# An adaLN block in float32 on one core: batched first norms, weights picked by predicated copies, and norms 2 and 3 scaled in one step

## The chip, the cores and the metric

The kernel runs on 1 core of one Trainium2 chip. The metric is the device time of one execution in microseconds, as the median of 3 runs: 206.32 us before the change (205.95 to 206.65).

## What is computed

The input x is 4 batches of 1024 rows of 128 numbers, all in float32. Cut to what matters:

```python
mod = (silu(c) @ wmod).reshape(4, 6, 1, 128)          # sa, ca, ga, sb, cb, gb per batch
ga = (2 * (ga >= 0) - 1) * maximum(abs(ga), 0.25)     # gb alike
h = layernorm(x) * (1 + ca) + sa                      # norm 1
q, k, v = h @ Wq.T + bq, h @ Wk.T + bk, h @ Wv.T + bv # 16 heads of 8
q, k = elu(q) + 1, elu(k) + 1
ctx = (q @ (k^T v)) / (q . (sum of k + 1e-6))         # linear attention, per head
hs = ctx @ Wd.T + bd + h
x = x + ga * (layernorm(hs, 1e-12) * gamma + beta)    # norm 2
h = layernorm(x) * (1 + cb) + sb                      # norm 3
h = butterfly(h @ W_exp + b_exp, up_weights)          # 9 stages on 512
h = butterfly(gelu(h + up_bias), down_weights)
x = x + gb * (h @ W_con + b_con + down_bias)
```

A butterfly is linear, so the kernel folds both into 128x512 matrices: stages 0 and 1 as small mixes, stages 2 to 8 as a product of chosen weights (`r_up`, `r_dn`).

## The kernel before

The 4096 rows are 32 tiles of 128, in 8 groups of 4 tiles; groups 2b and 2b+1 belong to batch b. Everything stays in SBUF. Each engine has one queue, written out by hand; the order of the calls in the block of an engine is the order of the work, and semaphores join the engines. An engine that waits holds all that stands behind it.

**Attention half.** For each group g: VectorE takes statistics of x (`stats1`, L750), GpSimd makes scale and offset of norm 1 (`scale1`, L408: epsilon, power, product, offset), ScalarE writes the norm (`norm1`, L593), TensorE transposes it (`transposes1`, L964), ScalarE saves that (`save_n1T`), TensorE multiplies by the batch's q and k weights (`qk_product`, L972), ScalarE forms the exponentials (`exps`, L606), and VectorE the maximum (`phi`, L768). `sums` (L984) adds up k^T n; `kv_products`, `save_kv`, `m_product` and `save_m` make the batch's 128x128 attention matrix. Then, per group: GpSimd multiplies q by the sum of k (`divisor`, L396, into `qz`), VectorE adds up per head, takes the reciprocal and divides (`divide`, L790, into `qn`), TensorE transposes (`q_transposes`), ScalarE saves (`save_qT`), TensorE multiplies (`attention`, L1027), and VectorE adds the residual and takes statistics (`attention_out`, L802). GpSimd's `scale2` (L419) makes scale and offset of norm 2, ScalarE writes it (`norm2`, L631), GpSimd multiplies by the gate row (`gated`, L403), VectorE adds it to x and takes statistics (`residual`, L818), and GpSimd's `scale3` (L429) and ScalarE's `norm3` (L639) do norm 3. GpSimd also multiplies the first norms by gamma (`scale_r`, L383) and adds beta's row to x (`add_beta`, L389).

**FFN half.** TensorE transposes norm 3 (`transposes3`), ScalarE saves it with shift and scale (`save_h3T`), `up` (L1043), `gelu` (L655) and `down` (L1055) follow, four chunks each, and VectorE's `final` adds the result. The down weights are per batch (`gate_w_down`, L439). A loop over i = 0 to 7, in each engine's block, interleaves FFN group i with norms 2 and 3 of group i+2 and the divisor of group i+4: one pass is called a turn. GpSimd's turn is

```python
if i + 2 < GROUPS: scale2(i + 2)
if i + 4 < GROUPS: divisor(i + 4)
if i + 3 < GROUPS: scale_r(i + 3)
if i + 2 < GROUPS: gated(i + 2)
if i + 3 < GROUPS: add_beta(i + 3)
if i + 2 < GROUPS: scale3(i + 2)
```

**Weights and gates.** VectorE sums 7 columns of bits of the partition number, GpSimd spreads them to a mask and its complement (L500 to L506), and each butterfly set is selected by two products and a sum over 1016 columns: the down set on GpSimd (L513 to L524), the up set on VectorE (L882 to L898). `product` (L288) then multiplies stage by stage. Nineteen small operations on GpSimd (L455 to L482) make the gate rows from `mrow`; they go through DRAM and come back spread over 128 partitions (`rep`). The first mix of the up weights is `f1`, the second `f2` (L905 to L931); the down weights are mixed on GpSimd (L544 to L562), called the mix below.

## Time and profile before

| | |
|---|---|
| median of 3 runs | 206.32 us |
| the profiled execution | 206.73 us, its span 204.9 us |
| GpSimd busy | 122.3 us (60%), 196 instructions |
| TensorE matmul busy | 136.3 us (67%), 705 instructions |
| ScalarE busy | 96.9 us (47%), 200 instructions |
| VectorE busy | 96.0 us (47%), 315 instructions |
| mean granted TensorE clock | 0.883 |

The span is the time from the first to the last instruction that the profile sees; the execution's own time has 1.8 us more around it. Busy shares are averages over halves with different limits, so they say little; the chain of waits says what each stretch waits for.

### The profile page before, as it was taken

To read this page: it belongs to the slowest core of one execution; us is meant where nothing else is said; L and a number is where in the kernel's file an instruction comes from. 1 tells how busy PE (TensorE), PEld (TensorE's weight loads), DVE (VectorE), ACT (ScalarE), POOL (GpSimd) and SP (SyncE) were. 2 spreads that over 40 slices of the span, in tenths; PEclk is the share of its full clock that TensorE was granted. 3 is DMA by queue.
4 is the path that set the end of the run, shared out by engine and by line. 5 is a ranking of instruction groups with operands and counts; after the bars stand their busy time and mean duration, and the time that the engine had idled before them with its cause. 6 is when DMAs were issued, how large, how long until landed. Compare 5 with 4: busy or idle time off the path is not lost.

```text
span 204.9 us, 2400 instructions
## 1 busy us (share of the span) xinstructions
PE 136.3 (67%) x705; PEld 102.6 (50%) x705; DVE 96.0 (47%) x315; ACT 96.9 (47%) x200; POOL 122.3 (60%) x196
## 2 busy tenths in 40 slices
PE   0118870477422963769185867979798779897993
PEld 0025460456312753659085437655484646564773
DVE  4036324014716699980541805819394584532011
ACT  2023651555840645352627425571918466475630
POOL 4053498899996009609058996895959695833000
PEclk9999996589985695885858896999999999999999
DMA  4659251600000000000000000010101001101011
GB/s 129 223 167 265 87 175 48 198 10 2 3 0 0 0 0 3 0 0 0 0 2 0 0 3 0 0 51 0 51 5 51 2 2 54 51 0 51 0 54 51
DMA packets 7472, 8.90 MB, mean 43 GB/s; under 512 B 2439, under 2 KB 3999, under 8 KB 7459
## 3 DMA queue, kind: packets, MB, share of 16 engines
q1 hardware_dynamic: 6731, 8.16, 12.3%
q10 hardware_dynamic: 728, 0.59, 0.9%
q8 instruction: 6, 0.10, 0.2%
q14 instruction: 7, 0.06, 0.1%
HBM read 6.64 MB, written 2.11 MB: 43 GB/s over the span
## 4 chain that ended last, share of the span: by engine, by line
POOL 48%; DVE 22%; PE 14%; issue 11%; ACT 3%; POOLq 0%
DVE x L822 5%; POOL nh L405 4%; POOL rs L434 4%; PE bank L1070 4%; POOL rs L413 3%; POOL rs L424 3%; PE bank L980 3%; POOL qz L400 3%; DVE bn L825 3%; POOL w_down_g L440 3%; POOL n L387 2%; PE bank L1052 2%; DVE f L923 2%; POOL n L296 2%; DVE qk L773 2%
## 5 line engine op out<-in xcount | busy, mean ns | idle before, releaser
L1070 PEld LDWEIGHTS bank<-w_down_g,act 128*128 128x128 f32 x256 | 32.0, 196 | 6.6 <-issue 6.6
L1070 PE MATMUL bank<-w_down_g,act 128*128 128x128 f32 x256 | 34.0, 283 | 0.0
L1052 PE MATMUL bank<-h3T,w_up 128*128 128x512 f32 x64 | 32.1, 606 | 0.5 <-ACT h3T L652 0.5
L822 DVE TENSOR_TENSOR x<-nh,x 128x512 f32<-128x512 f32 x8 | 10.8, 1350 | 32.4 <-POOL nh L405 32.4
L644 ACT ACTIVATE n<-x,nb,rs 128x128 f32<-128x128 f32 x32 | 13.2, 483 | 26.8 <-POOL nb L437 26.8
L773 DVE TENSOR_TENSOR qk<-e,bank 128x512 f32<-128x512 f32 x16 | 10.2, 681 | 30.5 <-ACT e L616 30.5
L660 ACT ACTIVATE act<-bank,b_up 128x512 f32<-128x512 f32 x32 | 20.9, 675 | 6.6 <-PE bank L1052 6.5
L969 PE MATMUL bank<-ident,n 128*128 128x128 f32 x32 | 7.5, 378 | 20.4 <-ACT n L597 20.3
L980 PE MATMUL bank<-wp,hT 128*128 128x256 f32 x64 | 21.0, 463 | 0.0
L611 ACT ACTIVATE e<-bank,one 128x512 f32<-128x512 f32 x16 | 11.0, 687 | 19.4 <-PE bank L980 19.3
L597 ACT ACTIVATE n<-x,nb,rs 128x128 f32<-128x128 f32 x28 | 11.6, 483 | 16.1 <-POOL nb L417 16.1
L969 PEld LDWEIGHTS bank<-ident,n 128*128 128x128 f32 x32 | 5.0, 194 | 23.6 <-ACT n L597 23.6
L635 ACT ACTIVATE nh<-hs,nb,rs 128x128 f32<-128x128 f32 x32 | 13.1, 483 | 6.6 <-POOL nb L427 6.6
L1024 PE MATMUL bank<-ident,qn 128*128 128x128 f32 x32 | 5.7, 304 | 15.7 <-DVE qn L798 15.7
L1032 PEld LDWEIGHTS bank<-m_mat,qT 128*128 128x128 f32 x64 | 9.9, 232 | 10.5 <-ACT qT L629 10.3
L980 PEld LDWEIGHTS bank<-wp,hT 128*128 128x128 f32 x64 | 14.2, 245 | 1.7
L1032 PE MATMUL bank<-m_mat,qT 128*128 128x128 f32 x64 | 11.0, 326 | 6.2 <-ACT qT L629 6.2
L1024 PEld LDWEIGHTS bank<-ident,qn 128*128 128x128 f32 x32 | 3.7, 150 | 20.8 <-DVE qn L798 20.8
L432 POOL TENSOR_SCALAR ve<-mv 128x4 f32<-128x4 f32 x8 | 1.8, 225 | 19.7 <-DVE mv L830 19.7
L1052 PEld LDWEIGHTS bank<-h3T,w_up 128*128 128x128 f32 x64 | 10.9, 201 | 5.3 <-issue 4.4
L835 DVE TENSOR_TENSOR x<-bank,x 128x512 f32<-128x512 f32 x8 | 5.5, 686 | 15.9 <-PE bank L1070 15.9
L411 POOL TENSOR_SCALAR ve<-mv 128x4 f32<-128x4 f32 x8 | 1.8, 230 | 17.2 <-DVE mv L758 16.8
(150 smaller groups left out, 302.8 us busy)
## 6 DMA issues: line engine op xcount, KB each, us to landing
x<-L_attn_input_tensor_dram SPq DMA_DIRECT2D x8, 256.0 KB, 8.1
out_dram<-x SPq DMA_DIRECT2D x8, 256.0 KB, 2.0
...
```

The source lines that it names most:

```text
L597: ins = sc_e.activation(n1[:, s, :], x[:, s, :], ACT.Identity, bias=nb1[:, s:s + 1], scale=rs1[:, s:s + 1])
L611: sc_e.activation(e[:, i % 4, :], bank[2 + i % 3][:, :], ACT.Relu, bias=one[:, :], scale=-1.0).then_inc(below_done, 1)
L635: ins = sc_e.activation(nh[:, g % 2, t, :], hs[:, g % 2, t, :], ACT.Identity, bias=nb2[:, g % 2, t:t + 1], scale=rs2[:, g % 2, t:t + 1])
L644: ins = sc_e.activation(n3[:, g % 2, t, :], x[:, 4 * g + t, :], ACT.Identity, bias=nb3[:, g % 2, t:t + 1], scale=rs3[:, g % 2, t:t + 1])
L660: sc_e.activation(act[:, g % 2, c, :], bank[2 + u % 3][:, :], ACT.Gelu, bias=b_up[:, c:c + 1]).then_inc(gelu_done, 1)
L773: dve.tensor_tensor(qk[:, s:s + 2, :].rearrange("p t d -> p (t d)"), e[:, i % 4, :], bank[2 + i % 3][:, :], ALU.max).then_inc(phi_done, 1)
L822: dve.tensor_tensor(tiles(x, g), nh[:, k, :, :], tiles(x, g), ALU.add).then_inc(x1_done, 1)
L969: ins = pe.transpose(to[:, t * P:(t + 1) * P], n1[:, 4 * g + t, :], ident[:, :])
L980: ins = pe.matmul(bank[2 + i % 3][:, t * 2 * D:(t + 1) * 2 * D], hT[:, g % 2, at:at + P], wp[:, b, 0:2 * D], start=True, stop=True)
L1032: ins = pe.matmul(bank[5][:, t * P:(t + 1) * P], qT[:, g % 2, t * P:(t + 1) * P], m_mat[:, g // 2, :], start=True, stop=True)
L1052: pe.matmul(bank[2 + u % 3][:, :], w_up[:, c, :], h3T[:, g % 2, :], start=True, stop=True).then_inc(up_mm, 1)
L1070: ins = pe.matmul(bank[6 + g % 2][:, t * P:(t + 1) * P], act[:, g % 2, c, t * P:(t + 1) * P], w_down_g[:, g // 2, c, :], start=False, stop ...
```

## The change

- **Norm 1.** `stats1` and `scale1` run over five batches of groups, `FIRST`: 0, 1, 2 and 3, 4 and 5, 6 and 7. The epsilon is added by VectorE. Group 0's scale stands ahead of `b_rep` in GpSimd's queue. All of x is loaded ahead of the weights.
- **Weights.** Stages 2, 7 and 8 are loaded shifted by one number in half of the partitions, so that the wanted number of each pair lies first. For stages 3 to 6 a `copy_predicated` on VectorE (`choose`) writes the second number over the first where a bit is set. Masks, complements and selection products go.
- **Gate rows** are made on VectorE, in 15 operations and casts, with one of them now made by ScalarE (`1 + ca` row).
- **Norms 2 and 3.** VectorE adds the epsilons of norm 2 of group n and norm 3 of group n-1 in one operation (`variances(n)`), and GpSimd makes both scales in one sequence on 8 columns (`scale23(n)`).
- **Exponentials** of both halves of a group in one instruction.
- **The order.** Attention work of group g runs one group earlier relative to the FFN; the loops are written anew. `residual(n)` now stands behind the attention output of group n+1.

```diff
+FIRST = ((0, 1), (1, 2), (2, 4), (4, 6), (6, 8))
@@ sync
+                load(2, 0, [[16, 64], [1, 2], [1, 15]])
+                for t in CHOOSE:
+                    load(t, 0, [[4 * 2 ** t, 2 ** (8 - t)], [0, 2 ** (t - 1)], [1, 4 * 2 ** t]])
+                for lo in range(2):
+                    load(7, lo, [[1, 2], [0, 32], [1, 511]])
+                load(8, 0, [[1, 2], [0, 64], [1, 1023]])
@@ gpsimd
+            def scale23(n):
+                k = n % 2
+                s = slice(0 if n < GROUPS else TILES, 2 * TILES if n > 0 else TILES)
+                pool.wait_ge(ve_done, n + 1)
+                used(pool, n3_done, n - 2)
+                pool.tensor_tensor(rs[:, k, s], ve[:, k, s], power[:, s], ALU.pow).then_inc(rs_done, 1)
+                pool.tensor_scalar(nm[:, k, s], mv[:, k, s, 0], -1.0, None, ALU.mult).then_inc(rs_done, 1)
+                pool.wait_ge(rs_done, 2 * n + 2)
+                pool.tensor_tensor(nb[:, k, s], nm[:, k, s], rs[:, k, s], ALU.mult).then_inc(ln_scale, 1)
...
             for i in range(GROUPS):
-                if i + 2 < GROUPS:
-                    scale2(i + 2)
-                if i + 4 < GROUPS:
-                    divisor(i + 4)
-                if i + 3 < GROUPS:
-                    scale_r(i + 3)
-                if i + 2 < GROUPS:
-                    gated(i + 2)
+                if i + 3 <= GROUPS:
+                    scale23(i + 3)
+                if i + 3 < GROUPS:
+                    gated(i + 3)
+                if i + 5 < GROUPS:
+                    divisor(i + 5)
+                if i + 4 < GROUPS:
+                    scale_r(i + 4)
                 if i + 3 < GROUPS:
                     add_beta(i + 3)
-                if i + 2 < GROUPS:
-                    scale3(i + 2)
@@ scalar
             def norm3(g):
-                sc_e.wait_ge(ln3_scale, g + 1)
+                k = (g + 1) % 2
+                sc_e.wait_ge(ln_scale, g + 2)
@@ vector
+            def choose(i):
+                dve.wait_ge(raw_in[i], RAW)
+                if i == 1:
+                    dve.wait_ge(bits_ready, len(CHOOSE))
+                for j, t in enumerate(CHOOSE):
+                    n = 4 * 2 ** t
+                    pair = raw[:, i, n:2 * n].rearrange("p (m i) -> p m i", i=2)
+                    dve.copy_predicated(pair[:, :, 0], bits[:, j:j + 1].bitcast(mybir.dt.int32).to_broadcast([P, n // 2]),
+                                        pair[:, :, 1]).then_inc(chosen_done, 1)
+            def variances(n):
+                k = n % 2
+                s = slice(0 if n < GROUPS else TILES, 2 * TILES if n > 0 else TILES)
+                if n == 0:
+                    dve.wait_ge(power_ready, 3)
+                dve.wait_ge(mv_done, min(2 * n + 1, 2 * GROUPS))
+                dve.tensor_tensor(ve[:, k, s], mv[:, k, s, 1], eps23[:, s], ALU.add).then_inc(ve_done, 1)
...
             for i in range(GROUPS):
+                if i + 3 < GROUPS:
+                    attention_out(i + 3)
                 if i + 2 < GROUPS:
-                    attention_out(i + 2)
-                if i + 3 < GROUPS:
-                    divide(i + 3)
+                    residual(i + 2)
+                    variances(i + 3)
                 if i > 0:
                     final(i - 1)
-                if i + 2 < GROUPS:
-                    residual(i + 2)
+                if i + 5 < GROUPS:
+                    divide(i + 5)
```

VectorE's queue in an FFN turn, before: the add of `residual` (L822), the attention output of the next group (L807), the division (L792 to L798), the FFN's final add (L835) and the next residual.

```order
L822 TENSOR_TENSOR x<-nh,x 128x512
L825 BN_STATS bn<-x 128x6 x4
L830 BN_AGGR mv<-bn 128x2 x4
L807 TENSOR_TENSOR hs<-bank,n 128x512
L811 BN_STATS bn<-hs 128x6 x4
L815 BN_AGGR mv<-bn 128x2 x4
L792 TENSOR_REDUCE den<-qz 128x64
L794 RECIPROCAL z<-den 128x64
L798 TENSOR_TENSOR qn<-qk,z 128x512
L835 TENSOR_TENSOR x<-bank,x 128x512
L822 TENSOR_TENSOR x<-nh,x 128x512
```

After, from one set of variances to the next:

```order
L807 TENSOR_TENSOR x<-bank,x 128x512
L756 TENSOR_REDUCE den<-qz 128x64
L758 RECIPROCAL z<-den 128x64
L762 TENSOR_TENSOR qn<-qk,z 128x512
L771 TENSOR_TENSOR hs<-bank,n 128x512
L775 BN_STATS bn<-hs 128x6 x4
L779 BN_AGGR mv<-bn 128x2 x4
L786 TENSOR_TENSOR x<-nh,x 128x512
L789 BN_STATS bn<-x 128x6 x4
L793 BN_AGGR mv<-bn 128x2 x4
L803 TENSOR_TENSOR ve<-mv,eps 128x8
```

The division (L756 to L762) of group n+2 now stands ahead of the attention output of n+1 (L771), the residual of n (L786) and the variances (L803).

GpSimd's queue in the same turn, before: `scale2` (L422 to L427), `divisor` (L400), `scale_r` (L387), `gated` (L405), `add_beta` (L394).

```order
L422 TENSOR_SCALAR ve<-mv 128x4
L424 TENSOR_TENSOR rs<-ve,power 128x4
L425 TENSOR_SCALAR nm<-mv 128x4
L427 TENSOR_TENSOR nb<-nm,rs 128x4
L400 TENSOR_TENSOR qz<-qk,ks_rep 128x512
L387 TENSOR_TENSOR n<-n,rep 128x512
L405 TENSOR_TENSOR nh<-nh,rep 128x512
L394 TENSOR_TENSOR x<-x,rep 128x512
```

After: `scale23` (L429 to L432), `gated` (L411), `divisor` (L406), `scale_r` (L395), `add_beta` (L400).

```order
L429 TENSOR_TENSOR rs<-ve,power 128x8
L430 TENSOR_SCALAR nm<-mv 128x8
L432 TENSOR_TENSOR nb<-nm,rs 128x8
L411 TENSOR_TENSOR nh<-nh,rep 128x512
L406 TENSOR_TENSOR qz<-qk,ks_rep 128x512
L395 TENSOR_TENSOR n<-n,rep 128x512
L400 TENSOR_TENSOR x<-x,rep 128x512
```

The divisor stood ahead of the gated product and was meant for the next turn's division; now it stands behind it, and the division that reads it belongs to the same turn.

TensorE's queue before the last group's qk product, after the change: `kv_products(2)`, `attention(2)`, the transposes of `qn` of group 3 (L1018), the small `b` product, then qk of group 7 (L974).

```order
L1002 MATMUL bank<-gT,ones_d 128x128
L1003 MATMUL bank<-gT,wp 128x128
L1026 MATMUL bank<-m_mat,qT 128x128 x4
L1018 MATMUL bank<-ident,qn 128x128 x4
L1174 MATMUL bank<-f,r_up 128x1 x4
L974 MATMUL bank<-wp,hT 128x256 x2
```

Before, the transposes of `qn` of group 3 stood in turn 0 of the FFN loop, behind every qk product.

## Rows read from the trace of the kernel before

**Rows 1.** The page, part 4: the chain that ended last, shares by engine.

```profile
POOL 48%; DVE 22%; PE 14%; issue 11%; ACT 3%; POOLq 0%
```

**Rows 2.** The page, part 2: clock granted to TensorE, 40 slices of 5.12 us.

```profile
PEclk9999996589985695885858896999999999999999
```

**Rows 3.** The timeline, GpSimd: start us, length us, line, operation, out<-in.

```profile
110.01 2.05 POOL L548 TENSOR_TENSOR q<-q,raw 128x512 f32<-128x512 f32 x2
...
116.95 1.61 POOL L440 TENSOR_TENSOR w_down_g<-w_down,rep 128x512 f32<-128x512 f32 x1
...
159.51 1.27 POOL L405 TENSOR_TENSOR nh<-nh,rep 128x512 f32<-128x512 f32 x1
...
163.96 0.23 POOL L432 TENSOR_SCALAR ve<-mv 128x4 f32<-128x4 f32 x1 [1.96 <-DVE mv L830]
...
170.35 1.26 POOL L405 TENSOR_TENSOR nh<-nh,rep 128x512 f32<-128x512 f32 x1 [1.10 <-ACT nh L635]
...
181.55 1.27 POOL L405 TENSOR_TENSOR nh<-nh,rep 128x512 f32<-128x512 f32 x1 [1.76 <-ACT nh L635]
184.96 0.23 POOL L432 TENSOR_SCALAR ve<-mv 128x4 f32<-128x4 f32 x1 [2.14 <-DVE mv L830]
185.27 1.04 POOL L434 TENSOR_TENSOR rs<-ve,power 128x4 f32<-128x4 f32 x1
```

**Rows 4.** The timeline, VectorE, attention half and FFN turns.

```profile
70.63 1.45 DVE L296 TENSOR_TENSOR n<-n,act 128x16 f32<-128x16 f32 x5
72.11 1.07 DVE L299 TENSOR_TENSOR r_up<-n,act 128x512 f32<-128x512 f32 x1
...
79.21 0.88 DVE L911 TENSOR_SCALAR f<-f,raw 128x129 f32<-128x129 f32 x4
80.13 1.14 DVE L916 SCALAR_TENSOR_TENSOR f<-f,raw 128x129 f32<-128x129 f32 x4
...
112.93 0.69 DVE L807 TENSOR_TENSOR hs<-bank,n 128x512 f32<-128x512 f32 x1 [1.66 <-PE bank L1032]
...
114.86 0.65 DVE L792 TENSOR_REDUCE den<-qz 128x64 f32<-128x512 f32 x1
...
116.14 1.28 DVE L798 TENSOR_TENSOR qn<-qk,z 128x512 f32<-128x512 f32 x1
...
143.75 0.69 DVE L798 TENSOR_TENSOR qn<-qk,z 128x512 f32<-128x512 f32 x1
...
182.86 0.69 DVE L822 TENSOR_TENSOR x<-nh,x 128x512 f32<-128x512 f32 x1 [5.20 <-POOL nh L405]
```

**Rows 5.** The timeline, ScalarE: exponentials, table load, last norm.

```profile
44.56 1.14 ACT L616 ACTIVATE e<-e 128x512 f32<-128x512 f32 x2
...
51.81 1.14 ACT L616 ACTIVATE e<-e 128x512 f32<-128x512 f32 x2
...
86.56 1.14 ACT L616 ACTIVATE e<-e 128x512 f32<-128x512 f32 x2
...
98.86 1.14 ACT L616 ACTIVATE e<-e 128x512 f32<-128x512 f32 x2
...
108.43 1.28 ACT L727 ACT_TABLE_LOAD   x1
...
186.94 1.65 ACT L644 ACTIVATE n<-x,nb,rs 128x128 f32<-128x128 f32 x4 [3.65 <-POOL nb L437]
```

**Rows 6.** The timeline, TensorE: transposes of group 7 and of the last norm.

```profile
79.94 1.11 PE L969 MATMUL bank<-ident,n 128*128 128x128 f32 x4 [3.78 <-ACT n L597]
...
188.64 0.65 PE L1040 MATMUL bank<-ident,n 128*128 128x128 f32 x4 [1.25 <-ACT n L644]
```

**Rows 7.** Groups by line, VectorE: statistics, a 384-column and a 4-column operation.

```profile
L754 DVE BATCH_NORM_STATS2 bn<-x 128x6 f32<-128x128 f32 x32 | 6.9, 278 | 0.9 <-DMA x<-L_attn_input_tensor_dram 0.9
...
L782 DVE TENSOR_TENSOR wp<-bank,b_rep 128x384 f32<-128x384 f32 x4 | 2.2, 552 | 1.3 <-PE bank L1001 1.3
...
L850 DVE TENSOR_SCALAR sa_d<-bank 128x4 f32<-128x4 f32 x1 | 0.2, 161 | 0.0
```

More of the change, by code:

```diff
@@ L203, in adaln_block_kernel @@
         d_ready = sem("d_ready")
-        sel_step = [sem(f"sel_step{i}") for i in range(2)]
+        bits_ready = sem("bits_ready")
+        chosen_done = sem("chosen_done")
         prod_step = [sem(f"prod_step{i}") for i in range(2)]
@@ L276, in used, with first_at @@
                 eng.wait_ge(s, value)
+        def first_at(g):
+            return [n for n, (lo, hi) in enumerate(FIRST) if lo <= g < hi][0]
         def per_tile(b, j):
@@ L317, in _ @@
                                                         ap=[[0, B], [1, D]])).then_inc(rows_in, 16)
+            for g in range(6, GROUPS):
+                load_x(g)
             sp.dma_start(w_raw[:, 3, :], Wd).then_inc(wd_in, 16)
@@ L612, in exps @@
                                     scale=-1.0).then_inc(below_done, 1)
[L613 to L616 removed]
+                k = 2 * g % 4
+                sc_e.wait_ge(below_done, 2 * g + 2)
+                sc_e.activation(e[:, k:k + 2, :], e[:, k:k + 2, :], ACT.Exp, scale=-1.0).then_inc(exp_done, 1)
             def save_g(b):
@@ L861, in _ @@
             stats1(2)
+            save_wp(1)
+            stats1(3)
             phi(0)
@@ L884, in _ @@
[L884 to L895 removed]
+            choose(0)
@@ L898, in _ @@
                 product(dve, 0, t, r_up).then_inc(r_up_ready if t == NS - 1 else prod_step[0], 1)
-            divide(1)
-            stats1(7)
-            phi(5)
-            attention_out(0)
+            save_kv(0)
+            phi(3)
             w0 = raw[:, 0, 0:8].rearrange("p (a o i) -> p a o i", a=2, o=2)
@@ L919, in _ @@
             ins.then_inc(mix_step, 1)
+            divide(0)
+            phi(4)
+            divide(1)
             dve.wait_ge(mix_step, 2)
@@ L931, in _ @@
             ins.then_inc(f2_ready, 1)
+            attention_out(0)
+            variances(0)
+            save_kv(1)
+            phi(5)
             divide(2)
+            attention_out(1)
+            residual(0)
+            variances(1)
             phi(6)
-            attention_out(1)
+            divide(3)
+            save_kv(2)
+            attention_out(2)
             phi(7)
-            residual(0)
-            save_kv(2)
+            residual(1)
+            variances(2)
             dve.wait_ge(tr_out, TR["b"] + 1)
@@ L1128, in _ @@
             kv_products(0)
+            transposes1(4)
             qk_product(3, 0)
+            pe.wait_ge(mask_step, 3)
+            m_product(0)
             sums(2)
             qk_product(3, 1)
-            pe.wait_ge(mask_step, 3)
-            m_product(0)
+            q_transposes(0)
             transposes1(5)
             qk_product(4, 0)
+            attention(0)
             sums(3)
             qk_product(4, 1)
-            q_transposes(0)
-            input_weights(3)
-            kv_products(1)
-            transposes1(6)
-            qk_product(5, 0)
-            pe.wait_ge(wp_ready, B)
-            attention(0)
-            m_product(1)
-            sums(4)
-            qk_product(5, 1)
-            q_transposes(1)
             pe.wait_ge(r_dn_ready, 1)
@@ L1155, in _ @@
             ins.then_inc(tr_mm, 1)
+            q_transposes(1)
+            kv_products(1)
+            transposes1(6)
+            pe.wait_ge(hs_done, 1)
+            pe.wait_ge(wcon_in, 16)
+            pe.wait_ge(tr_out, TR["d"] + 1)
+            for c in range(CH):
+                ins = pe.matmul(bank[5][:, c * P:(c + 1) * P], rT_dn[:, c, :], wcon_s[:, c, :], start=True, stop=True)
+            ins.then_inc(q0_mm, 1)
+            qk_product(5, 0)
+            m_product(1)
+            sums(4)
+            qk_product(5, 1)
+            pe.wait_ge(q0_ready, 1)
+            attention(1)
+            q_transposes(2)
             transposes1(7)
             qk_product(6, 0)
-            attention(1)
-            sums(5)
-            qk_product(6, 1)
-            q_transposes(2)
-            kv_products(2)
             pe.wait_ge(hs_done, 2)
@@ L1169, in _ @@
             ins.then_inc(wup_mm, 1)
+            sums(5)
+            qk_product(6, 1)
+            kv_products(2)
+            pe.wait_ge(wup_ready, 1)
+            attention(2)
+            q_transposes(3)
             to = bank_for("b")
@@ L1175, in _ @@
             qk_product(7, 0)
+            m_product(2)
             sums(6)
             qk_product(7, 1)
-            m_product(2)
-            pe.wait_ge(wup_ready, 1)
-            pe.wait_ge(wcon_in, 16)
-            pe.wait_ge(tr_out, TR["d"] + 1)
-            for c in range(CH):
-                ins = pe.matmul(bank[5][:, c * P:(c + 1) * P], rT_dn[:, c, :], wcon_s[:, c, :], start=True, stop=True)
-            ins.then_inc(q0_mm, 1)
+            attention(3)
             sums(7)
```

383 lines of the change are left out of this document (156 added, 227 removed).

## The prediction, made before the changed kernel ran

> **What bounds the kernel now.** I read the chain of waits first. GpSimd holds 48% of the chain that ended last, VectorE 22%, TensorE 14% [rows 1]. TensorE never leads for long: its granted clock stands at 5 to 9 tenths in the attention half, where it starves, and at 9 in the FFN turns from 125 us on [rows 2], where its queue still waits for the norms. So I read GpSimd's timeline in two FFN turns. From one gated product to the next there are 10.84 us (159.51 to 170.35), 12.3 where a `w_down_g` product lies between; all of it is GpSimd's own queue, but for 4.45 us from the start of the gated product until VectorE's residual and its statistics come back (163.96) [rows 3]. In the last turn, with no GpSimd work beside it, that same return took 3.41 us (181.55 to 184.96) [rows 3]: VectorE's add, 0.69 there [rows 4], waits for GpSimd when both read. Last I read ScalarE and TensorE for four marks: the exponentials of groups 2, 3 and 7 end at 45.70, 52.95 and 100.00 [rows 5], and the last norm's transposes start at 188.64 [rows 6]. After these TensorE runs a tail whose order the change leaves alone, so I count the change in that start.
>
> **The load it removes.** GpSimd loses the masks, the selections, the gate rows, sixteen epsilon additions for norms 2 and 3, and one scaling sequence of each pair. What remains is one power for both norms. On 4 columns it took 1.04 us (185.27) [rows 3]. An addition on 4 columns, the 184.96 row, took 0.23, so most of 1.04 is work per column and I price 8 columns at 0.23 + 2 x 0.81, about 1.88. The bounds are 1.04 (flat) and 2.08 (double). With the power at 1.88, from its start to ScalarE's norm are 1.67 (185.27 to 186.94) [rows 3, 5] + 0.84 = 2.5 us.
>
> **The new turn.** The order shows what the diff hides: in VectorE's queue the division of group n+2 now stands ahead of attention_out(n+1) and residual(n), and in GpSimd's queue the divisor that it waits for stands behind gated(n). Before, the divisor was issued one turn ahead. Let g be the start of gated(n); GpSimd's products take 1.27 [rows 3]. Divisor g+1.27 to 2.54; scale_r to 3.81; add_beta to 5.08. VectorE: reduce and reciprocal from 2.55, 1.28 long (114.86 to 116.14 is reduce, reciprocal and hops) to 3.83; then the product `qn`, 0.69 alone and 1.28 beside GpSimd [rows 4], which here runs beside add_beta: 5.1. Attention_out takes 1.93 (112.93 to 114.86) [rows 4]: 7.0. Residual with statistics, GpSimd now idle or done: 2.0 (the 3.41 less 1.31 of the gated product and hop, [rows 3, 4]): 9.0. The variances, moved to VectorE, 0.3 with hops (estimate from the 0.31 between 184.96 and 185.27). Power to norm 2.5: 11.8. Norm and hop 1.7 (186.94 row): **13.5**, and 12.9 if `qn` isn't held. I take 13.2 and have three such turns (n = 3, 4, 5): 39.6 us. From gated(6), without a divisor: scale_r 2.5, attention_out 4.5, residual 6.5, variances 6.8, power to norm 9.3, gated(7) 11.0. From gated(7): add_beta 2.55, residual beside `w_down_g`, so 1.04 longer (4.45 less 3.41), 5.6, variances 5.9, power of 4 columns to norm 7.6, norm and hop 9.3. Sum from gated(3) to the last transposes: 39.6 + 11.0 + 9.3 = 59.9. So GpSimd's shorter queue brings nothing here: it idles while VectorE divides.
>
> What of `qn` beside add_beta? The rows show 1.28 for 0.69 [rows 4]. The Trainium skill (SBUF — State Buffer, Who interferes with whom) says that a VectorE instruction with two SBUF inputs and a GpSimd instruction that reads SBUF exclude each other for a whole instruction, whoever starts first. By that rule `qn`, ready at g+3.83, would start only when add_beta ends at 5.08 and end at 5.8, 0.7 later in each of three turns, so the end would be 2 us above mine; by the row it is 5.1.
>
> **From the last exponential to gated(3).** Call E the end of group 7's exponential, before at 100.00. Table load 1.28 (moved ahead of the norms) and norm2(1) 1.7: gated(1) starts at E+3.0, and the down-weight mix behind it at 4.25, 6.94 long (110.01 to 116.95) [rows 3, 5]: 11.2. Power to norm2(2) 13.7, gated(2) 15.4, `w_down_g` and divisor(4) to 19.2. VectorE's division(4) 21.1, attention_out(3) 23.0, residual(2) 25.0, variances 25.3, power to norm 27.8, gated(3) E+29.6. Together the last transposes start at E + 29.6 + 59.9 = E + 89.5; before it was E + 88.6. The FFN half is a wash.
>
> **SyncE's queue.** The loads of groups 4 to 7 move ahead of the rows, `Wd` and both weight sets, and each set has nine loads for eight, two of them of half the partitions. I cost this at nothing: the early x loads feed statistics that VectorE reaches later than they landed before, VectorE asks for the first set at 35 and for the second near 43, and the rows' round trip through DRAM, which starts when VectorE has made them at some 31, ends near 42, when GpSimd has finished its products. If a set came later than 43, all that follows would move by as much.
>
> **The attention half.** The first steps gain: norm 1 of group 0 no longer waits behind `b_rep`, and the gate rows leave GpSimd, where the norm of group 3, and with it the transposes, waited. They do not gain all of it, since VectorE must first do 16 tiles of statistics ahead of phi(0), 8 tiles and some fifteen row operations ahead of phi(1) and save_wp(3), on which `Wd`'s transpose waits. I walk these (32 tiles' statistics have 0.28 each and a tile's aggregate some 0.09 more; a row operation is bounded by 0.15 and 0.55, [rows 7] have both ends, and I take 0.3 with its hop) to save_wp(3) at 34.9 and the exponential of group 2 at 41.4, against 45.70. Bounds 39 and 43. The trace of before has no predicated copy; eight of up to 64 columns are priced at 0.2 each, between the same ends.
>
> Then the cover goes. Each step from here is VectorE or GpSimd, then TensorE, then ScalarE, in one chain:
> - To exponential 3: phi(2) 1.2, copies 0.9, products 2.6 (1.45 and 1.07, [rows 4]), save_kv(0) 0.6, then m_product(0), which stands ahead of sums(2): 1.9, last qk product 1.1, relu and exponential 1.8: 10.1, before 7.25 [rows 5]. 51.5, before 52.95.
> - To 4: phi 1.2, first half of the mix 2.1 (79.21 to 81.3) [rows 4], division(0) 2.0, its transposes 0.9 at the half clock, and the block from the next transposes to the end of its exponential, 7.76 (79.94 [rows 6] to 87.70 [rows 5], the same instructions) : 14.0, 13.2 if TensorE is warm; I take 13.6.
> - To 5: phi and division(1) 3.2, second half of the mix 2.1, attention_out's add 0.7, `q0` product 1.5 (8 of the 28 matmuls that take 6.0 of the block's 7.76), qk 1.0, m_product and copies 1.4, sums, qk, relu and exponential 3.0: 12.9.
> - To 6: phi, division(2) 3.2, the block with the `w_up` product in the place of attention and warmer 8.1: 11.3.
> - To 7: norm2(0) 1.6, gated(0), residual(0) and statistics 4.45 (scale_r runs beside) [rows 3], variances 0.3, power and scale 2.3 (the 2.5 less the hop), divisor(3) 1.3, division(3) 2.0, transposes of `qn` 0.9, `b` 1.0, qk, m, sums, qk 4.6, relu and exponential 1.8: 20.2. TensorE's order now has q_transposes(3) ahead of qk_product(7, 0); before, neither the norm nor division(3) lay on this path.
> E = 51.5 + 13.6 + 12.9 + 11.3 + 20.2 = 109.5, with bounds 103 (TensorE warm all along, flat power) and 114 (half clock all along). Before 100.00: **+9.5**.
>
> **Sum.** 109.5 + 89.5 = 199.0 against 188.64: +10.4. The profiled execution took 206.73 and would take 217.1; the median of the runs is 0.4 lower, so 216.7. I say **216.5**. A measurement of this kernel can tell about 0.3% from no change.
>
> **Rivals.**
> *The divisors come in time, faster.* If VectorE found them ready, as before, GpSimd's queue would lead with 2.5 + 1.7 + 4 x 1.27 + 0.6 = 9.9 a turn, and the path to exponential 7 would stay near the 12.3 of before: 216.5 - 3 x 3.3 - 7.9 = 198.7. For it: in the FFN turns of before VectorE never waits for a divisor. Against: both orders. It decides for faster as soon as the two places together give back 10.4. Chance 0.2, from 194 to 205.
> *The power is flat.* 1.04 for 8 columns takes 0.84 off seven powers on the chain: 210.6. Chance 0.15.
> *The two engines hold each other more.* Moved rows, predicated copies and `qn` each held a whole GpSimd instruction, 0.6 to 1.2 us in some six places, and TensorE at 1.2 GHz in the attention half (E near 113): 223. Chance 0.1.
> *It moves idle time only*: the start's gain of 4 us is kept and the four steps to exponential 7 come to 48 us, not 58: 206.5. Chance 0.05.
> *My walk as it stands*, 213 to 221: 0.5.
>
> **Numbers.** Walk, flat power and holding are slower: 0.75. Same 0.04, faster 0.21. The range 203.5 to 222 leaves out most of the first rival and half of the third, about 0.2. The likeliest case has 213 to 221 for itself.
>
> **What would show it.** Right: GpSimd's busy share falls below a half and its idle time before the power of norms 2 and 3 is put down to VectorE; in the FFN turns VectorE idles for `qz`, and gated products are 12.9 to 13.5 apart; the exponential of group 7 ends near 109; the 8-column power takes 1.9; from its end to the last transposes 89 to 90. Wrong: turns of 10 us or less, `qz` never waited for, or group 7's exponential before 103. If the power takes 1.0, the size is wrong and the mechanism isn't.

## The result and the profile after

The changed kernel takes **238.72 us** (median of 4 runs, 237.99 to 239.97), the kernel before 206.13 in the same comparison: ratio 1.1635, 95% interval 1.151 to 1.176. The profiled execution has a span of 236.5 us, against 204.9. The forecast was 216.5 with a range to 222: the sign was right, but the loss is three times what I predicted. The ratios here and below compare only executions in the faster of two clock states, while the medians are of all executions, so the two don't always match.

The page, parts 1 and 4 of the changed kernel (busy time; the chain that ended last, shares by engine; PE is TensorE, PEld its weight loads, DVE VectorE, ACT ScalarE, POOL GpSimd, SPq SyncE's queue, issue a stretch in which the profile shows no wait):

```profile
PE 143.8 (61%) x705; PEld 109.3 (46%) x705; DVE 99.2 (42%) x346; ACT 97.7 (41%) x193; POOL 89.2 (38%) x115
...
DVE 21%; PE 20%; issue 17%; POOL 15%; SPq 14%; DMA 8%; ACT 5%; POOLq 0%; ACTq 0%; DVEq 0%
```

GpSimd, which held 48% of the chain in [rows 1], holds 15%. Two entries of some size are ones that the chain of before did not have: SyncE's queue (SPq), 14%, and a transfer, 8%. To see what they wait for I read the queue itself. SyncE's timeline of the changed kernel, from the weight sets on (start us, length us, line, out<-in):

```profile
11.48 4.91 SPq L316 DMA_DIRECT2D raw<-_L_ffn_down_weights_dram  x8
...
23.86 11.65 SPq L316 DMA_DIRECT2D raw<-in_L_ffn_up_weights_dram  x8
...
39.44 1.00 SPq L351 DMA_DIRECT2D rows_dram<-h3T  x1
54.19 1.75 SPq L354 DMA_DIRECT2D rep<-rows_dram  x4
```

and the same of the kernel before:

```profile
17.23 8.95 SPq L328 DMA_DIRECT2D raw<-in_L_ffn_up_weights_dram  x7
...
31.58 0.28 SPq L345 DMA_DIRECT2D rows_dram<-h3T  x1
36.43 1.75 SPq L348 DMA_DIRECT2D rep<-rows_dram  x4
```

`rows_dram` is issued 7.9 us later than before (39.44 for 31.58), and from it to the loads of `rep` it takes 14.75 us for 4.85. Even the issuing is held: the eight pieces of the up set take 11.65 us of SyncE, 1.46 each, where before seven took 8.95, 1.28 each. TensorE, VectorE and GpSimd of the changed kernel show who waits:

```profile
35.47 1.13 PE L1106 MATMUL bank<-ident,q 128*128 128x128 f32 x4 [9.28 <-DMA bexp_s<-in_L_ffn_b_exp_dram]
```
```profile
37.91 0.56 DVE L746 TENSOR_TENSOR wp<-bank,b_rep 128x384 f32<-128x384 f32 x1 [5.76 <-PE bank L995]
...
43.45 1.28 DVE L727 TENSOR_TENSOR qk<-e,bank 128x512 f32<-128x512 f32 x2 [4.29 <-ACT e L560]
53.40 0.77 DVE L741 COPY_PREDICATED raw<-bits,raw 128x16 f32<-128x16 int32 x4 [8.67 <-DMA raw<-in_L_ffn_up_weights_dram]
...
57.24 0.27 DVE L751 TENSOR_SCALAR ks_rep<-bank 128x128 f32<-128x128 f32 x1
...
65.47 3.10 DVE L890 TENSOR_SCALAR f<-f,raw 128x129 f32<-128x129 f32 x4
```
```profile
42.19 1.54 POOL L297 TENSOR_TENSOR r_dn<-n,raw 128x512 f32<-128x512 f32 x1
59.68 2.50 POOL L395 TENSOR_TENSOR n<-n,rep 128x512 f32<-128x512 f32 x2 [15.95 <-DMA rep<-rows_dram]
```

The first to wait is TensorE, 9.28 us until 35.47, for `bexp_s`, a load of 2 KB that is queued behind the down set: it lands 15.9 us after its issue, 9.7 before. Save_wp(3) stands behind it, at 37.91 where I had its end at 34.9. Then VectorE asks for the up set at 44.7 and stands until 53.40; `save_kv(0)` (57.24), on which exponential 3 depends, stands behind it in its queue. GpSimd stands from 43.7 until 59.68 for `rep`. When it comes, GpSimd runs seven products in a row, to 68.30, and the last three run beside VectorE's first mix, which takes 3.10 us for what [rows 4] has as 0.88.

ScalarE's exponentials and the last norms of the changed kernel:

```profile
42.36 1.06 ACT L560 ACTIVATE e<-e 128x1024 f32<-128x1024 f32 x1
...
63.18 1.06 ACT L560 ACTIVATE e<-e 128x1024 f32<-128x1024 f32 x1
...
102.66 1.06 ACT L560 ACTIVATE e<-e 128x1024 f32<-128x1024 f32 x1
...
124.87 1.06 ACT L560 ACTIVATE e<-e 128x1024 f32<-128x1024 f32 x1
...
215.76 1.64 ACT L589 ACTIVATE n<-x,nb,rs 128x128 f32<-128x128 f32 x4
```

The exponentials of groups 2, 3, ..., 7 end at 43.42, 64.24, 80.24, 92.36, 103.72 and 125.93. The steps to 4, 5, 6 and 7 are 16.0, 12.1, 11.4 and 22.2 (forecast 13.6, 12.9, 11.3 and 20.2); the one to 3 is 20.8 where I had 10.1. So E is 125.93 for the 109.5 predicted, **16.4 us late, 10.7 of them in the single step in which VectorE and GpSimd wait for DMA**. Another 2.0 lie ahead of it (43.42 for 41.4), behind the wait for `bexp_s`; what that wait cost shows only beside the kernels with spread loads, further down.

The FFN turn, on the other hand, is the one that was predicted. GpSimd and VectorE of the changed kernel from gated(3) to gated(4):

```profile
155.28 1.27 POOL L411 TENSOR_TENSOR nh<-nh,rep 128x512 f32<-128x512 f32 x1 [1.76 <-ACT nh L579]
156.50 1.28 POOL L406 TENSOR_TENSOR qz<-qk,ks_rep 128x512 f32<-128x512 f32 x1
157.73 1.28 POOL L395 TENSOR_TENSOR n<-n,rep 128x512 f32<-128x512 f32 x1
158.97 1.27 POOL L400 TENSOR_TENSOR x<-x,rep 128x512 f32<-128x512 f32 x1
...
164.88 1.67 POOL L429 TENSOR_TENSOR rs<-ve,power 128x8 f32<-128x8 f32 x1 [2.96 <-DVE ve L803]
...
168.81 1.26 POOL L411 TENSOR_TENSOR nh<-nh,rep 128x512 f32<-128x512 f32 x1 [1.76 <-ACT nh L579]
```
```profile
157.81 0.69 DVE L756 TENSOR_REDUCE den<-qz 128x64 f32<-128x512 f32 x1 [6.55 <-POOL qz L406]
...
159.12 1.66 DVE L762 TENSOR_TENSOR qn<-qk,z 128x512 f32<-128x512 f32 x1
160.71 0.68 DVE L771 TENSOR_TENSOR hs<-bank,n 128x512 f32<-128x512 f32 x1
...
164.63 0.17 DVE L803 TENSOR_TENSOR ve<-mv,eps 128x8 f32<-128x8 f32 x1
```

VectorE idles 6.55 us for `qz`, whose product stands behind the gated one, and then walks division, attention_out, residual and variances, at the end of which GpSimd, done with its products, idles 2.96 us. The turn takes 13.53 us (13.2 predicted); the next two take 13.52 and 13.54.

### The profile page after: what moved, and what is told of

It is laid out like the page before. It is cut to its first block, busy times and chain, and to the rows that moved or that the text cites. A ratio compares the mean times of both kernels' runs of the same rounds, so it can differ in the third digit from the quotient of the medians.

```text
span 236.5 us, 2348 instructions
## 1 busy us (share of the span) xinstructions
PE 143.8 (61%) x705; PEld 109.3 (46%) x705; DVE 99.2 (42%) x346; ACT 97.7 (41%) x193; POOL 89.2 (38%) x115
## 3 DMA queue, kind: packets, MB, share of 16 engines
q1 hardware_dynamic: 6707, 8.15, 10.1%
## 4 chain that ended last, share of the span: by engine, by line
DVE 21%; PE 20%; issue 17%; POOL 15%; SPq 14%; DMA 8%; ACT 5%; POOLq 0%; ACTq 0%; DVEq 0%
DMA raw<-in_L_ffn_up_weights_dram 8%; SPq L316 7%; PE bank L1064 6%; POOL rs L429 5%; PE bank L1046 4%; PE bank L974 3%; POOL qz L406 3%; SPq L308 2%; DVE bn L789 2%; DVE bn L775 2%; DVE den L756 2%; DVE x L786 2%; PE bank L987 2%; DVE hs L771 2%; DVE z L758 2%
## 5 line engine op out<-in xcount | busy, mean ns | idle before, releaser
L1064 PEld LDWEIGHTS bank<-w_down_g,act 128*128 128x128 f32 x256 | 33.6, 204 | 7.3 <-issue 7.3
L1046 PE MATMUL bank<-h3T,w_up 128*128 128x512 f32 x64 | 34.0, 638 | 0.9 <-ACT h3T L598 0.9
L429 POOL TENSOR_TENSOR rs<-ve,power 128x8 f32<-128x8 f32 (+1 forms) x9 | 13.7, 1526 | 41.9 <-DVE ve L803 41.8
L1018 PE MATMUL bank<-ident,qn 128*128 128x128 f32 x32 | 6.9, 355 | 34.4 <-DVE qn L762 34.4
L579 ACT ACTIVATE nh<-hs,nb,rs 128x128 f32<-128x128 f32 x32 | 13.2, 481 | 32.9 <-POOL nb L432 32.9
L411 POOL TENSOR_TENSOR nh<-nh,rep 128x512 f32<-128x512 f32 x8 | 10.1, 1267 | 41.0 <-ACT nh L579 41.0
L974 PE MATMUL bank<-wp,hT 128*128 128x256 f32 x64 | 22.6, 494 | 0.0
L1018 PEld LDWEIGHTS bank<-ident,qn 128*128 128x128 f32 x32 | 4.8, 179 | 38.2 <-DVE qn L762 36.6
L756 DVE TENSOR_REDUCE den<-qz 128x64 f32<-128x512 f32 x8 | 5.5, 684 | 31.5 <-POOL qz L406 31.5
L1026 PE MATMUL bank<-m_mat,qT 128*128 128x128 f32 x64 | 11.3, 332 | 10.8 <-ACT qT L573 10.8
L1026 PEld LDWEIGHTS bank<-m_mat,qT 128*128 128x128 f32 x64 | 10.4, 239 | 14.5 <-ACT qT L573 14.1
L395 POOL TENSOR_TENSOR n<-n,rep 128x512 f32<-128x512 f32 x8 | 10.2, 1276 | 16.0 <-DMA rep<-rows_dram 16.0
L974 PEld LDWEIGHTS bank<-wp,hT 128*128 128x128 f32 x64 | 15.0, 257 | 1.9
L786 DVE TENSOR_TENSOR x<-nh,x 128x512 f32<-128x512 f32 x8 | 8.2, 1028 | 18.1 <-POOL nh L411 12.1
L573 ACT COPY qT<-bank 128x512 f32<-128x512 f32 x8 | 4.6, 576 | 22.5 <-PE bank L1018 22.5
L807 DVE TENSOR_TENSOR x<-bank,x 128x512 f32<-128x512 f32 x8 | 5.5, 687 | 19.0 <-PE bank L1064 19.0
L589 ACT ACTIVATE n<-x,nb,rs 128x128 f32<-128x128 f32 x32 | 13.1, 486 | 0.0
```

The lines of the kernel that those rows point to most:

```text
L429: pool.tensor_tensor(rs[:, k, s], ve[:, k, s], power[:, s], ALU.pow).then_inc(rs_done, 1)
L579: ins = sc_e.activation(nh[:, g % 2, t, :], hs[:, g % 2, t, :], ACT.Identity, bias=nb[:, g % 2, t:t + 1], scale=rs[:, g % 2, t:t + 1])
L589: ins = sc_e.activation(n3[:, g % 2, t, :], x[:, 4 * g + t, :], ACT.Identity, bias=nb[:, k, TILES + t:TILES + t + 1], scale=rs[:, k, TILES ...
L786: dve.tensor_tensor(tiles(x, g), nh[:, k, :, :], tiles(x, g), ALU.add).then_inc(x1_done, 1)
L974: ins = pe.matmul(bank[2 + i % 3][:, t * 2 * D:(t + 1) * 2 * D], hT[:, g % 2, at:at + P], wp[:, b, 0:2 * D], start=True, stop=True)
L1018: ins = pe.transpose(to[:, t * P:(t + 1) * P], qn[:, g % 2, t, :], ident[:, :])
```

## The experiments

Two questions: what made the loads late, and whether the two new chains (the FFN turn, the stretch to exponential 7) have their price from order alone. Theory for the first: stages 7 and 8 of each weight set are loaded by patterns whose slowest dimension is 2 (`[[1, 2], [0, 64], [1, 1023]]`), so that each transfer runs on two of the sixteen DMA engines only. Stage 7 had a 2 there before too (`[[512, 2], [0, 64], [1, 512]]`); new is the 2 of stage 8, which has twice the bytes, 512 of the set's narrow 768 KB. Rival: the shift by one number makes each descriptor slow.

**Spread loads, e1.** The same bytes with the same shift, cut so that the slowest dimension is 32 or 64:

```
-                for lo in range(2):
-                    load(7, lo, [[1, 2], [0, 32], [1, 511]])
-                load(8, 0, [[1, 2], [0, 64], [1, 1023]])
+                for q in range(4):
+                    row(7, 32 * q, 32, 512 * (q // 2) + (q % 2), 511)
+                for q in range(2):
+                    row(8, 64 * q, 64, q, 1023)
```

`row` issues a source pattern `[[0, rows], [1, count]]`.

> The changed kernel with the same shifted loads cut up: stage 7 of each weight set as four transfers of 32 partitions and stage 8 as two of 64, each with a source pattern whose slowest dimension is 32 or 64 in place of 2. Same bytes, same data, same 4-byte shift; three more issues per set. Theory (a transfer is spread over as many DMA engines as its pattern's slowest dimension lets it, so the 511 KB of stage 8 ran on two engines and everything queued on those two landed late): VectorE gets the up set at 38 to 43 instead of 53.4, GpSimd gets rep at 42 to 46 instead of 59.7, group 7's exponential ends at 109 to 113 instead of 125.9, the whole kernel takes 221 to 227. Rival (the shift makes every descriptor start off its boundary and halves what an engine moves): up set still near 53, time still near 238. Second rival (it is the order of the loads and the nine issues per set): no change or slightly slower, 238 to 241.

Measured 224.06 us (221.52 to 225.73), ratio to before 1.0803 [1.0661, 1.0945], for 1.1635 of the change. Three more issues per set did not undo the gain. SyncE's timeline of e1:

```profile
19.71 3.15 SPq L316 DMA_DIRECT2D raw<-in_L_ffn_up_weights_dram  x5
22.91 3.07 SPq L328 DMA_DIRECT2D raw<-in_L_ffn_up_weights_dram  x6
...
29.61 0.26 SPq L358 DMA_DIRECT2D rows_dram<-h3T  x1
30.99 1.76 SPq L361 DMA_DIRECT2D rep<-rows_dram  x4
```

The up set's issues take 3.15 + 3.07 us for 11.65, and `rep` is asked for at 30.99 for 54.19. GpSimd no longer waits for `rep` at all, nor VectorE for the set. Windows of 6 us, first the changed kernel, then e1 (busy time and instructions of PE, PEld, DVE, ACT and POOL; the last three columns are TensorE's granted clock, the DMA engines' mean busy share, GB/s):

```profile
44.00:50.00 6.00, 3.10 (x12) 2.01 (x10) 0.73 (x2) 1.70 (x4) 0.00 (x0) 0.61 0.13 52
50.00:56.00 6.00, 0.00 (x0) 0.00 (x0) 2.40 (x10) 0.00 (x0) 0.00 (x0) 0.50 0.15 53
```
```profile
44.00:50.00 6.00, 3.62 (x15) 3.47 (x16) 2.21 (x5) 0.85 (x2) 3.84 (x4) 0.72 0.02 5
50.00:56.00 6.00, 0.47 (x3) 0.06 (x1) 3.65 (x11) 3.29 (x6) 1.11 (x1) 0.77 0.00 0
```

In the changed kernel, while the last set is still coming, the share of the sixteen engines stands at 0.13, which is two in sixteen; e1 has moved the same bytes by 38 us. (In the window from 38 to 44 it is at 0.00.) Group 7's exponential ends at 113.45, just above the 109 to 113 given, and 12.5 us ahead of the changed kernel's. TensorE no longer waits for `bexp_s`, which lands 4.3 us after its issue, and save_wp(3) starts at 32.73 for 37.91.

**Without the shift, e3 and e4.** e3 is e1, e4 the changed kernel, each with the shift of one number taken out; each ran once.

```
e3:  row(7, 32 * q, 32, 512 * (q // 2) + 0 * (q % 2), 511)      row(8, 64 * q, 64, 0 * q, 1023)
e4:  load(7, lo, [[0, 2], [0, 32], [1, 511]])                   load(8, 0, [[0, 2], [0, 64], [1, 1023]])
```

> The spread loads of e1, with the shift of one number taken off stages 7 and 8, so that the weights chosen in these two stages are wrong; all else as e1. Spread theory: within 1% of e1. Shift rival: here the time falls, from near 238 to below 225.

> The changed kernel with its own patterns of slowest dimension 2 for stages 7 and 8, but without the shift of one number (the weights chosen in these two stages are wrong). Spread theory: like the changed kernel, 237 to 240, up set near 53 (unless the repeats are merged into one dimension, then like e1). Shift rival: the time falls to 220 to 227.

e3 took 222.16 us, within e1's range; e4 took 238.65, the changed kernel's own time, and its up set came at 52.95. So the shift costs nothing that shows here, and the narrow pattern sets the loss. Four kernels cross shift and spread, and only the spread moves the time clearly. The Trainium skill (DMA: Bandwidth & Descriptors, Why a DMA increments its semaphore by 16 and not by 1) says it as a rule: the number of engines is the largest, up to 16, that divides the slowest dimension other than 1 of both patterns. By that rule 2 engines here and 16 in e1; the 0.13 agrees. The same page (How a descriptor splits into AXI transactions) counts extra fetches for descriptors that don't start on a boundary; no run here shows a cost of them.

**The kernel before with a narrow stage 8, e2.**

```
-   ap=[[n, 2 ** (8 - t)], [0, 2 ** (t - 1)], [1, n]]
+   ap=([[n, 2 ** (8 - t)], [0, 2 ** (t - 1)], [1, n]] if t < 8 else [[0, 2], [0, 64], [1, n]])
```

> The kernel before, with only the source pattern of its stage-8 loads written as 2 x 64 repeats of the row instead of 128 repeats: same data, same number of loads, no shift. Spread theory, if the pattern reaches the DMA as it is written: the up set and rep land 8 to 15 us later than before, and the time goes from 206 to 212 to 222. Rivals (shift, or order of loads): 206, no change. If the two repeats are merged into one dimension on the way, 206 as well, and the DMA share of the slices behind the issue will look like that of the kernel before.

Measured 206.48 against 206.65, ratio 0.9932 [0.9875, 0.999]: no loss. My price was wrong, and the mechanism wasn't: with stage 7, e2 has within 1 KB the same 768 KB per set on patterns with a 2 as the changed kernel, and its DMA share from 44 to 50 us is the same 0.13. SyncE's timeline of e2:

```profile
53.79 1.75 SPq L349 DMA_DIRECT2D rep<-rows_dram  x4
```

GpSimd's, and under it GpSimd's and VectorE's of the kernel before:

```profile
60.89 1.26 POOL L388 TENSOR_TENSOR n<-n,rep 128x512 f32<-128x512 f32 x1
```
```profile
60.92 1.26 POOL L387 TENSOR_TENSOR n<-n,rep 128x512 f32<-128x512 f32 x1
```
```profile
53.66 1.21 DVE L882 TENSOR_TENSOR act<-raw,w_down_g 128x1016 f32<-128x1016 f32 x1
```

`rep` is asked for at 53.79 for 36.43, as late as in the changed kernel, and GpSimd first uses it at 60.89 (60.92 without the edit). In the kernel before GpSimd had masks, selections and gate rows to do until then, and VectorE first reads the up set at 53.66. **`rep` could come 17.4 us later there at no cost, and what covered it was GpSimd's work.** The change took that work away and in the same edit made the loads slow. The narrow loads cost some 15 us in the one schedule and nothing in the other.

**Only the up set narrow, e5.** e1 with the changed kernel's patterns for the up set alone.

> e1, with only the down-weight set's stages 7 and 8 spread; the up-weight set's go as in the changed kernel, on patterns of slowest dimension 2. In the changed kernel the two narrow sets were issued from 11.5 us on and the second had landed at 53.4, so a narrow set takes some 21 us on its two engines. Theory: here the up set, issued from 19.7 us on, lands at 39 to 43, about when VectorE asks for it, so nearly nothing is lost: 222 to 229. Rival (each narrow set costs its share of the 14.7 us by itself): 230 to 233.

228.73 us in one run, at the upper end of the range. The set came at 43.05, the late end of the 39 to 43 worked out from 21 us per narrow set. VectorE asked for it at 38.30, earlier than I had taken, and waited 4.74 us:

```profile
43.05 0.77 DVE L753 COPY_PREDICATED raw<-bits,raw 128x16 f32<-128x16 int32 x4 [4.74 <-DMA raw<-in_L_ffn_up_weights_dram]
```
```profile
49.35 2.49 POOL L407 TENSOR_TENSOR n<-n,rep 128x512 f32<-128x512 f32 x2 [12.05 <-DMA rep<-rows_dram]
```

GpSimd waited 12.05 us for `rep`. One run doesn't tell 228.7 well from the rival's 230. What speaks for the theory is the landing time: the up set was issued from about the same time on (19.43 for 20.87) and came 10.35 us earlier than in the changed kernel, where a narrow set stands ahead of it.

**The divisor ahead of the gated product, x3** (on e1):

```
                     scale23(i + 3)
+                if i + 5 < GROUPS:
+                    divisor(i + 5)
                 if i + 3 < GROUPS:
                     gated(i + 3)
-                if i + 5 < GROUPS:
-                    divisor(i + 5)
```

> e1 (spread loads) with one exchange in GpSimd's FFN loop: the divisor of group n+2 is issued ahead of gated(n) in place of behind it, in the time in which GpSimd waits for ScalarE's norm. Theory (three FFN turns are a chain gated - divisor - division - attention_out - residual - variances - power - norm, because VectorE's division stands ahead of the residual): the turns from gated 3 to gated 6 fall from 13.5 to 10.4 to 10.9 us each, VectorE's idle time for qz falls from about 31 to under 24 us, and the time from 224 to 214.5 to 217. Rival (the turn is bound by VectorE's or TensorE's own work, or by the joined norms alone): turns stay above 12.5, time 221 or more.

Measured 215.72 us (215.14 to 218.27), ratio 1.0461 [1.0379, 1.0543]. The turns are 11.47, 11.16 and 11.49 us for 13.53: 6.4 us in all. Between the profiled executions the rest of the difference lies in E, 109.40 in this one and 113.45 in e1's, which the exchange doesn't touch. VectorE's idle time for `qz` falls to 20.6 from 31.4. The turn did not reach the 10.4 to 10.9 expected. GpSimd and VectorE of x3 in its second turn:

```profile
150.19 1.27 POOL L418 TENSOR_TENSOR nh<-nh,rep 128x512 f32<-128x512 f32 x1 [0.53 <-ACT nh L586]
151.42 1.73 POOL L402 TENSOR_TENSOR n<-n,rep 128x512 f32<-128x512 f32 x1
...
161.35 1.27 POOL L418 TENSOR_TENSOR nh<-nh,rep 128x512 f32<-128x512 f32 x1 [0.53 <-ACT nh L586]
```
```profile
151.01 1.01 DVE L769 TENSOR_TENSOR qn<-qk,z 128x512 f32<-128x512 f32 x1
153.24 0.69 DVE L778 TENSOR_TENSOR hs<-bank,n 128x512 f32<-128x512 f32 x1 [1.23 <-POOL n L402]
```

`scale_r` takes 1.73 for 1.27 beside `qn` (1.01 for 0.69), and attention_out then waits 1.23 us for it: the next thing that is late is `scale_r`.

**The path to exponential 7, x4, and both together, x5** (on e1). Three moves of x4, shortened:

```
VectorE:  attention_out(1)  phi(6)  residual(0)  variances(1)  divide(3)
TensorE:  qk_product(7, 0)  sums(6)  qk_product(7, 1)  q_transposes(3)  "b"  m_product(2)
ScalarE:  exps(7)  save_qT(3)  b_raw  save_m(2)
```

> e1 (spread loads) with the order around group 7's products changed on three engines: VectorE does phi(6) ahead of residual(0) and variances(1); TensorE does both halves of qk_product(7) ahead of the transposes of group 3's qn and of the bias product, and m_product(2) behind them; ScalarE does group 7's exponentials ahead of save_qT(3), b_raw and save_m(2). Theory (the new chain norm2(0) - gated(0) - residual(0) - variances(1) - power - divisor(3) - division(3) - transposes stands ahead of exponential 7 by order alone): from exponential 6 to 7 it takes 7 to 11 us, not 22; gated(1) starts near 103, not 116.5; time 209 to 213. Rival (that work has to be done before the FFN turns anyway and the wait only moves behind exponential 7): gated(1) at 112 or later, time 219 or more.

> x3 and x4 together. If both theories hold and the two savings lie on one path they add up: 199 to 204, faster than the kernel before. If one of the two gives back what the other gains: above 207.

x4 took 217.22 us, ratio 1.05 [1.0437, 1.0563], x5 210.53, ratio 1.0198 [1.0138, 1.0259]. Both missed their ranges by 4 to 7 us. The two savings nearly add up, 8.3 and 6.8 us by the medians, 13.5 together, so x5's miss is largely x4's. From exponential 6 to 7 it takes 9.47 us for 22.15, as expected, but gated(1) came only 7.05 earlier (109.43 for 116.48), where exponential 7 came 13.3 earlier. ScalarE of x4 shows why:

```profile
99.08 1.06 ACT L567 ACTIVATE e<-e 128x1024 f32<-128x1024 f32 x1
103.57 0.59 ACT L580 COPY qT<-bank 128x512 f32<-128x512 f32 x1 [3.43 <-PE bank L1024]
...
106.13 0.27 ACT L575 COPY m_mat<-bank 128x128 f32<-128x128 f32 x1 [0.90 <-PE bank L1018]
...
107.71 1.65 ACT L586 ACTIVATE nh<-hs,nb,rs 128x128 f32<-128x128 f32 x4
```

The scale of norm2(1) was there at 99.1 (GpSimd, 98.90 plus 0.21); the norm ran at 107.71, behind three saves that wait for division(3) or for products that stand behind its transposes in TensorE's queue. Half of what exponential 7 had gained was only moved behind it.

**norm2(1) ahead of these saves, x6** (on x5):

```
 exps(7)
+preload_act_table(Gelu)
+norm2(1)
 save_qT(3)  b_raw  save_m(2)
-preload_act_table(Gelu)
-norm2(1)
```

> x5 with ScalarE's table load and norm2(1) moved up to stand right behind group 7's exponentials, ahead of save_qT(3), b_raw and save_m(2). Theory (x4 brought exponential 7 forward by 13 us, but gated(1) by 7 only, because norm2(1), whose scale was ready at 99.1, stood behind three saves that wait for division(3)): gated(1) 5 to 6.5 us earlier, time 210.5 to 204 to 206. Rival (the saves are needed as early): gated(1) earlier but gated(2) not, time 209 or more.

204.07 us (201.73 to 206.77), ratio 0.9892 [0.9785, 1.0]. Gated(1) starts 3.04 us behind exponential 7, 9.31 in x5. The two orders and this one, with spread loads, give back the change's loss: the interval reaches from below the kernel before to level with it.

**Mix and save_kv early, x7** (on x6): GpSimd mixes the down weights between divisor(2) and gated(0) in place of behind gated(1), and VectorE does save_kv(0) right behind phi(2).

> x6 with two more moves: GpSimd mixes the down weights (7.4 us) ahead of gated(0), in its idle time, in place of between gated(1) and the power of norm2(2); VectorE does save_kv(0) ahead of the copies and products of the up set. Theory: gated(1) to gated(2) falls from 12.5 to 7.5 to 10 us; exponential 2 to exponential 3 falls from 11 to 14 to below 10; time 196 to 201, below the kernel before. Rival (TensorE or VectorE is by now the bound there): 202 or more.

201.76 us, ratio 0.9847 [0.9745, 0.9948]; just above the range, and overlapping x6's interval. Gated(1) to gated(2) is 9.97 us for 12.42, exponential 2 to 3 is 7.29 for 14.37. But 3 to 4 then takes 17.2 us for 13.7:

```profile
40.79 4.98 DVE L747 COPY_PREDICATED raw<-bits,raw 128x16 f32<-128x16 int32 x4
...
54.09 0.69 DVE L768 TENSOR_TENSOR qn<-qk,z 128x512 f32<-128x512 f32 x1
```

The four copies of the up set, with GpSimd at work beside them all along, took 4.98 us for 3.07 in x6 and 0.77 alone, and division(0), whose transposes stand ahead of group 5's on TensorE, ends behind them at 54.78 for 56.22. Of the 7.1 us gained at exponential 3, 3.5 are left at exponential 4.

**The end, x9 and x8.** The forecast had the norms set the last transposes. x9 is e1 with norm2(7) behind save_h3T(5) on ScalarE; x8 is x7 with that move.

```
+                if i + 4 < GROUPS:
-                if i + 3 < GROUPS:
                     norm2(i + 3)
                 gelu(i, 2)  ...  save_h3T(i + 1)
+                if i + 4 == GROUPS:
+                    norm2(i + 3)
                 gelu(i, 3)
```

> e1 (spread loads) with norm2(7) moved on ScalarE behind gelu(4, 2) and save_h3T(5), in the one turn i = 4; nothing else. Theory (in the changed kernel the norms run one group further ahead of the FFN products, so at the end TensorE has some 28.7 us of products left behind save_h3T(5), and that save stands behind norm2(7), which waits for its power; the last transposes are TensorE's own queue and not the norm's): TensorE starts up(5) about 3 us earlier and the time falls by 2.2 to 3.3 us, from 224 to about 221. Rival (the last norm sets the end, as the prediction had it): no change or slower, since norm2(7) comes a little later.

> x7 with the move of x9. If the end is TensorE's queue here too: 1 to 3 us below x7. If the tighter turns have already brought the norm of group 7 ahead of its need: like x7.

x9 took 222.78 us, ratio 1.0751 [1.0625, 1.0877], which overlaps e1's: no gain that can be told. From E to the end of the span it is 111.0 us, and 110.5 in e1. I should have read the price first: TensorE of the changed kernel, waits and last transposes:

```profile
196.89 1.16 PE L1026 MATMUL bank<-m_mat,qT 128*128 128x128 f32 x8 [1.41 <-ACT qT L573]
...
207.80 1.98 PE L1046 MATMUL bank<-h3T,w_up 128*128 128x512 f32 x4 [0.90 <-ACT h3T L598]
...
220.22 0.60 PE L1034 MATMUL bank<-ident,n 128*128 128x128 f32 x4
```

TensorE waits 0.90 us for that save, and that is all that the move could bring; and in x9, where the wait at the attention product ahead was 2.32 us for e1's 1.42, the products behind it ran at first slower (1.60, 1.91 and 2.32 us for 1.16, 1.06 and 1.88) at a granted clock of 0.76 from 182 to 186 us, where e1's has 1.00. So x9 is not a clean test of 0.9 us. The theory stands one step earlier than I had put it: in the changed kernel **from 196.89 to the end of its last product at 233.29 TensorE waits only once, for 0.90 us**, so all but that of these 36.4 us is its own queue, and the norm of group 7 (done at 217.4) waits for TensorE until 220.22. x8 took 201.04, ratio 0.9788 [0.9719, 0.9856], x7 to within its interval. It has the lowest median, 2.1% below the kernel before.

## Why the prediction was wrong, point by point

**SyncE's queue, costed at nothing: this step failed.** It counted nine loads for eight and the moved x loads, and it had the demand right (VectorE asks "for the second near 43"; it asked at 44.7). It took the landing for granted. I read the bytes and the number of loads in the diff, and not the shape of the pattern: stage 8 went from a slowest dimension of 128 to 2, and the 2 that stage 7 had all along I had not seen either. The profiles put this at 15.5 us: E is 125.93, and 113.45, 109.90, 109.40 and 109.02 in the four kernels with spread loads that are otherwise the same as far as E (e1, e3, x3, x9; mean 110.4). By the medians it is 238.72 - 224.06 = 14.7, by the ratios (1.1635 and 1.0803 of 206.13) 17.2. Of the 15.5, 5.3 had been lost by the end of exponential 2 (43.42, mean 38.1 in the four), behind TensorE's wait for `bexp_s`; 8.8 more in the step to exponential 3 (20.8, mean 12.0), in the wait for the up set; 1.4 behind it. So the down set's lateness costs too, and not only that of the set that VectorE was seen to wait for; with the down set alone spread (e5), exponential 2 ends at 36.99 and E is 116.01. The prediction named the switch ("if a set came later than 43, all that follows would move by as much") but gave it no chance. The slack that hid the same lateness before was work that the change removes (e2).

**E, 109.5.** With the loads spread the four profiles have 109.0 to 113.5, but two misses cancel in that, so that 110.4 lies so near to 109.5 is in part luck. Exponential 2 ended at 35.6 to 39.5 for 41.4, and the five steps from there took 69.8 to 73.9 us for 68.1; the step to 7 alone had 22.2 in e1 for 20.2. What spreads the four isn't settled; the 113.45 belongs to the longest of e1's executions. They differ most up to exponential 3, where VectorE's first copies of the up set took between 0.89 and 3.07 us.

**E to gated(3), 29.6:** 29.35. **Turns of 13.2:** 13.53, 13.52, 13.54. (The residual's 3.41 less 1.31 is 2.10, not the 2.0 that the walk takes; it took 2.0.) **gated(6) to gated(7), 11.0:** 10.72. The mechanism (VectorE's division stands ahead of the residual, the divisor behind the gated product) is shown by x3, which exchanges only the divisor and the gated product.

**`qn` beside add_beta:** g+5.1 by the row, 5.8 by the rule of the Trainium skill (SBUF — State Buffer, Who interferes with whom), g+5.5 measured (159.12 + 1.66, g at 155.28). `qn` took 1.66 us and ended 0.54 behind add_beta's end at 160.24; alone it takes 0.69. The trace lies between, somewhat nearer to the rule.

**The power on 8 columns, 1.88:** 1.67 us, on 4 columns 1.04, so each column has 0.16 and 0.4 are fixed; I had 0.23 fixed, and 0.23 + 2 x 0.81 is 1.85, not 1.88. The flat-power rival (1.04) is out. In seven powers this is 1.5 us, most of which the longer `qn` used up.

**From gated(7) to the last transposes, 9.3: failed.** It took 13.6 (206.59 to 220.22). The power came where I had it (212.45, g+5.9), but ScalarE ran the norm at 215.76, and TensorE came to its transposes later still. The norms run a group further ahead of the FFN products than before, so what sets the end is TensorE's queue behind the last attention product, and E to the last transposes was 94.3, not 89.5. The prediction took the last norm for the path there. This second step is small beside the loads, but with them spread the forecast would still have been low: e1's 224.06 lies above 222 too.

**The sum.** 16.4 + 4.8 = 21.2 on the profiled 217.1 gives 238.3; that execution took 238.17. From the last transposes to the end of the span it is 16.3 us, as before.

**The rivals.** That the divisors come in time is ruled out by the 6.55 us of VectorE's idle time, that only idle time moves by the sum. The two engines hold each other more than I had it in places (the mix 3.10 for 0.88), but that followed from the late `rep`. None of them was the case that came.
